# Centring gated keys times values before the scan, in a transformer block on eight cores

## The edit

1. `center_mem`, the centring product of the scanned memory, goes. `center_keys` applies the same matrix to input gate times key times value, ahead of the scan and ahead of the scaling by the keys' norms. The decay and the keys' norm are one number for a head and token, so centring goes through both. `keep_keys` copies the centred product from the bank to SBUF, with the constant scale; `scan_input` multiplies by the norms.
2. The memory now comes out of the scan centred, in SBUF. ScalarE squares it there. `keep_mem`, two copies of 256 columns scaled by `mn_w`, goes; `scale_mem` multiplies by a `mn_w` that was scaled once (`scale_weights`).
3. `scan_input`, `scan`, `mem_squares`, `sum_mem`, `scale_mem`, `center_out`, `out_squares`, `sum_out` and `scale_out` work on 256 columns (128 channels) at a time, with a semaphore count for each. The two chunks of the second centring lie in two banks.
4. The eps and scale step of every layer norm (12 of them) moves from GpSimd to VectorE (`norm_eps`). GpSimd keeps the power.
5. The identity matrix is made on GpSimd and no longer waits for the table of constants.
6. The lists of TensorE, VectorE, ScalarE and GpSimd are in a new order. The idle products are 5 more around the first transposes (`keep_clock`, 9 to 14) and as many as before later on, at other places.

```diff
-            def rstd(i, t, stat, done, ln, scale):
-                pool.wait_ge(*stat[t].at(i, 2))
+            def rstd(i, t, stat, done, ln):
+                pool.wait_ge(*stat[t].at(i, 3))
...
-                pool.tensor_scalar(ln[2][i][:, t, :], ln[1][i][:, t, 1:2], 1.0 / scale ** 2, EPS / scale ** 2, ALU.mult, ALU.add).then_inc(done[t].sem, 1)
-                pool.wait_ge(*done[t].at(i, 1))
                 pool.tensor_tensor(ln[2][i][:, t, :], ln[2][i][:, t, :], power[:, :], ALU.pow).then_inc(done[t].sem, 1)
...
+            pool.affine_select(ident, idle[:, 0:P], [[-1, P]], ALU.not_equal, 1.0, 0, 1).then_inc(ident_ready, 1)
...
-            def mem_squares(i):
+            def keep_keys(i):
                 act.wait_ge(*ctr_ps.at(i, 1))
-                act.activation(both(msq[i]), bank_c[i][:, :], ACT.Square).then_inc(mem_square.sem, 1)
-
-            def keep_mem(i, c):
-                act.wait_ge(*ctr_ps.at(i, 1))
-                act.activation(memw[i][:, c, :], bank_c[i][:, c * TOK:(c + 1) * TOK], ACT.Copy,
-                               scale=mn_w[:, c:c + 1]).then_inc(mem_kept.sem, 1)
+                act.activation(both(kvt[i]), bank_c[i][:, :], ACT.Copy, scale=KEY_SCALE).then_inc(keys_kept.sem, 1)
+
+            def mem_squares(i, c):
+                act.wait_ge(*mem_ready.at(i, c + 1))
+                act.activation(msq[i][:, c, :], memt[i][:, c, :], ACT.Square).then_inc(mem_square.sem, 1)
...
-            def center_mem(i):
-                pe.wait_ge(*mem_ready.at(i, 1))
+            def center_keys(i):
+                pe.wait_ge(*gated_kv.at(i, 1))
                 for c in range(KC):
-                    ins = centered(bank_c[i], memt[i], c)
+                    ins = pe.matmul(bank_c[i][:, c * TOK:(c + 1) * TOK], center, kvt[i][:, c, :], start=True, stop=True,
+                                    skip_group_check=True)
                 ins.then_inc(ctr_ps.sem, 1)
...
+            def center_out(i, c):
+                pe.wait_ge(*z_ready.at(i, c + 1))
+                pe.matmul(centered_columns(i, c), center, zt[i][:, c, :], start=True, stop=True,
+                          skip_group_check=True).then_inc(zctr_ps.sem, 1)
...
-            keep_clock(9)
-            turn_x(0)
+            keep_clock(11)
+            keep_clock(1)
+            turn_x(0, 0)
+            turn_x(0, 1)
+            keep_clock(2)
             project_v(0)
...
+            def norm_eps(i, t, ln, stat, scale):
+
+                dve.wait_ge(*stat[t].at(i, 2))
+                dve.tensor_scalar(ln[2][i][:, t, :], ln[1][i][:, t, 1:2], 1.0 / scale ** 2, EPS / scale ** 2, ALU.mult,
+                                  ALU.add).then_inc(stat[t].sem, 1)
...
-            def scan_input(i):
+            def scan_input(i, c):
 
                 dve.wait_ge(*rk_ps.at(i, 1))
-                dve.wait_ge(*gated_kv.at(i, 1))
-                dve.scalar_tensor_tensor(both(kvt[i]), both(kvt[i]), KEY_SCALE, bank_a[i][:, :], ALU.mult,
-                                         ALU.mult).then_inc(b_ready.sem, 1)
-
-            def scan(i):
-                dve.wait_ge(*b_ready.at(i, 1))
+                dve.wait_ge(*keys_kept.at(i, 1))
+                dve.tensor_tensor(kvt[i][:, c, :], kvt[i][:, c, :], bank_a[i][:, c * TOK:(c + 1) * TOK],
+                                  ALU.mult).then_inc(b_ready.sem, 1)
+
+            def scan(i, c):
+                dve.wait_ge(*b_ready.at(i, c + 1))
                 dve.wait_ge(*decay_ready.at(i, 1))
-                dve.tensor_tensor_scan(both(memt[i]), at[i][:, :, :, :].rearrange("p c b s -> p (c b s)"), both(kvt[i]), 0.0, ALU.mult,
-                                       ALU.add).then_inc(mem_ready.sem, 1)
+                dve.tensor_tensor_scan(memt[i][:, c, :], at[i][:, c, :, :].rearrange("p b s -> p (b s)"), kvt[i][:, c, :], 0.0,
+                                       ALU.mult, ALU.add).then_inc(mem_ready.sem, 1)
...
-            def scale_mem(i):
+            def scale_mem(i, c):
 
                 dve.wait_ge(*rm_ps.at(i, 1))
-                dve.wait_ge(*mem_kept.at(i, KC))
-                dve.scalar_tensor_tensor(both(zt[i]), both(memw[i]), ROOT_SCALE, bank_d[i][:, :], ALU.mult,
-                                         ALU.mult).then_inc(mem_scaled.sem, 1)
+                dve.wait_ge(weights_scaled, 1)
+                dve.scalar_tensor_tensor(zt[i][:, c, :], memt[i][:, c, :], mn_scale[:, c:c + 1], bank_d[i][:, c * TOK:(c + 1) * TOK],
+                                         ALU.mult, ALU.mult).then_inc(mem_scaled.sem, 1)
```

More of the change, by code:

```diff
@@ L180, in build @@
         msq, osq = (shaped(part(0, 512), by_chunk, c=KC) for _ in range(2))
-        memw, outw = (shaped(part(512, 512), by_chunk, c=KC) for _ in range(2))
+        outw = shaped(part(512, 512), by_chunk, c=KC)
         memt, og = (shaped(part(1024, 512), by_chunk, c=KC) for _ in range(2))
@@ L224, in build @@
         y_stored = plain("y_stored")
[L227 removed]
+        ln1_stat, ln1_rstd = ([signal(f"ln1_{m}{t}", per) for t in range(TT)] for m, per in (("stat", 3), ("rstd", 1)))
         xn_ready = signal("xn_ready", TT)
@@ L741, in _ @@
+            key_squares(0)
+            keep_x(1, 0)
+            spread_decay()
+            first_tap(1, 0)
+            keys_values(0)
             input_gate(0, 0)
             input_gate(0, 1)
+            keep_x(1, 1)
+            first_tap(1, 1)
+            keys_values(1)
+            conv_activation(1, 0)
             decay_gate(0, 0)
+            weight_high(0)
+            widen_mask()
+            conv_activation(1, 1)
+            keys_transposed(0)
+            query_squares(1)
             decay_gate(0, 1)
-            weight_high(0)
+            keep_keys(0)
@@ L771, in _ @@
             output_gate(0, 1)
-            widen_keys(1)
+            keep_out(0, 1)
+            decay_gate(1, 0)
+            router_high()
+            decay_gate(1, 1)
+            keep_keys(1)
             keys_transposed(1)
+            mem_squares(1, 0)
+            mem_squares(1, 1)
+            keys_again(0)
+            queries_high(0, 0)
             weight_high(6)
@@ L818, in _ @@
             expert_tanh(0, 5)
+            queries_high(1, 1)
+            weight_high(10)
+            keys_again(1)
             expert_high(0, 2)
-            queries_high(1, 1)
             maxima_transposed(1, 0)
+            expert_tanh(0, 6)
+            expert_tanh(0, 7)
             exps(1, 0)
             exps(1, 1)
-            expert_tanh(0, 6)
+            exps(1, 2)
+            exps(1, 3)
+            maxima_transposed(1, 1)
             weights_spread(0)
-            exps(1, 2)
+            expert_tanh(0, 8)
+            exps(1, 4)
+            values_out(1, 0)
             expert_high(0, 3)
-            exps(1, 3)
-            expert_tanh(0, 7)
+            exps(1, 5)
             expert_high(0, 4)
-            maxima_transposed(1, 1)
-            exps(1, 4)
-            exps(1, 5)
+            exps(1, 6)
+            exps(1, 7)
+            values_out(1, 1)
+            expert_tanh(0, 9)
             expert_high(0, 5)
[L835 to L841, removed]
             values_out(1, 2)
             values_out(1, 3)
+            expert_high(0, 6)
             expert_high(0, 7)
             expert_tanh(0, 10)
+            weight_high(11)
             expert_high(0, 8)
@@ L905, in turned, with turn_x @@
                 return ins
-            def turn_x(i):
-                for t in range(TT):
-                    pe.wait_ge(*xn_ready.at(i, t + 1))
-                    if t == 0:
-                        pe.wait_ge(consts_ready, 1)
-                    ins = turned(xn[i], bank_a[i], t)
-                ins.then_inc(xt_ps.sem, 1)
+            def turn_x(i, t):
+                pe.wait_ge(*xn_ready.at(i, t + 1))
+                if t == 0:
+                    pe.wait_ge(ident_ready, 1)
+                ins = turned(xn[i], bank_a[i], t)
+                if t == TT - 1:
+                    ins.then_inc(xt_ps.sem, 1)
             def across(out, w, x, i, ready, loaded=()):
@@ L1020, in spread_out, with sum_out @@
+            def sum_out(i, c):
+                if c == 0:
+                    pe.wait_ge(*mem_scaled.at(i, KC))
+                    pe.wait_ge(*q_eps.at(i, 1))
+                    sums_begin(bank_d[i][:, 0:TT * HEADS], e_q[i][:, :, :].rearrange("p t h -> p (t h)"))
+                pe.wait_ge(*out_square.at(i, c + 1))
+                ins = head_sums(bank_d[i][:, 0:TT * HEADS], osq[i], (c,), onto=True)
+                if c == KC - 1:
+                    ins.then_inc(out_sums.sem, 1)
             def spread_out(i):
@@ L1254, in _ @@
             project_gamma(0)
+            project_q(1)
+            turn_keys(0)
+            center_keys(0)
             spread_keys(0)
-            turn_keys(0)
-            project_q(1)
-            center_mem(0)
+            project_ig(1)
             project_k(1)
-            sum_mem(0)
-            project_ig(1)
+            sum_mem(0, 0)
+            sum_mem(0, 1)
```

(142 more changed lines are left out.)

434 lines of the change are left out of this document (207 added, 227 removed).

## The program it belongs to

```python
def _group_norm(x2d, w, b, groups, eps):            # 16 heads of 16 channels
    xg = x2d.reshape(N, groups, C // groups)
    mu = xg.mean(-1, keepdims=True)
    var = ((xg - mu) ** 2).mean(-1, keepdims=True)
    return ((xg - mu) * rsqrt(var + eps)).reshape(N, C) * w + b

# the mixer, on xn = layernorm(x)
q, k = l2norm(xn @ Wq.T), l2norm(xn @ Wk.T)          # per head
v = xn @ Wv.T
input_gate = sigmoid(x_conv @ Wig.T + b_ig)          # x_conv = silu(causal depthwise conv of xn)
gamma = sigmoid(x_conv @ Wg.T + b_g)                 # one decay for each head and token
bterm = input_gate * k * v
mem_t = gamma_t * mem_{t-1} + bterm_t                # scan over tokens
mem_n = _group_norm(mem, mn_w, mn_b, 16, eps)
out = _group_norm(mem_n * q, gn_w, gn_b, 16, eps)
x = x + (out * sigmoid(x_conv @ Wog.T + b_og)) @ Wo.T
# then cross attention on layernorm(x), with ctx_512 as keys and values,
# then 8 routed experts (top 2) and a shared one on layernorm(x)
x = x + xattn(layernorm(x), ctx_512, ctx_512)
x = x + ffn(layernorm(x))
```

## Baseline

| | |
|---|---|
| time, median of 3 runs | 142.74 us (141.87 to 162.89) |
| the profiled execution: its time, and span of its slowest core | 142.74 us, 141.0 us |
| busy TensorE (PE) | 131.2 us, 93% |
| busy VectorE (DVE) | 107.5 us, 76% |
| busy ScalarE (ACT) | 77.9 us, 55% |
| busy GpSimd (POOL) | 42.7 us, 30% |
| chain that ended last | PE 81%, DVE 8%, issue 2%, ACT 2%, DMA 2% |

### Its profile

One profiled execution on the slowest core, in us unless ns is written; L12 is line 12 of the kernel. 1 busy time (PEld: TensorE's weight loads), 2 busy tenths in 40 slices (PEclk: granted clock), 3 DMA queues, 4 the chain that ended last, 5 costly groups with the idle time before them and its releaser, 6 DMA issues.

```text
span 141.0 us, 2982 instructions; the slowest of 8 cores (139.2 to 141.0 us)
## 1 busy us (share of the span) xinstructions
PE 131.2 (93%) x999; PEld 101.7 (72%) x999; DVE 107.5 (76%) x295; ACT 77.9 (55%) x172; POOL 42.7 (30%) x83
## 2 busy tenths in 40 slices
PE   6789999999999988877999999999999999999991
PEld 2168896888966554346488868777999888988880
DVE  0549189989989799988889999957668793437892
ACT  3143847995698829997332535867334314545420
POOL 6405001000030400004103410855746436796000
PEclk9999999999999999999999999999999999999998
DMA  4999999940000000000000000000000000001012
GB/s 98 200 265 267 330 331 339 323 159 2 0 0 5 0 0 0 0 0 5 0 0 2 5 0 0 0 7 0 5 0 2 0 2 5 0 0 42 0 37 74
DMA packets 3678, 8.83 MB, mean 63 GB/s; under 512 B 560, under 2 KB 2224, under 8 KB 3664
## 3 DMA queue, kind: packets, MB, share of 16 engines
q1 hardware_dynamic: 3376, 8.41, 19.8%
q10 hardware_dynamic: 288, 0.23, 0.6%
HBM read 8.12 MB, written 0.52 MB: 61 GB/s over the span
## 4 chain that ended last, share of the span: by engine, by line
PE 81%; DVE 8%; issue 2%; ACT 2%; DMA 2%; POOL 1%; DVEq 0%; POOLq 0%
PE bank_a L892 13%; PE bank_b L892 13%; PE bank_c L1226 10%; PE bank_a L922 6%; PE bank_d L922 4%; PE bank_b L922 3%; PE bank_d L1226 3%; PE bank_b L1074 3%; PE bank_c L986 3%; PE bank_d L958 3%; PE bank_c L922 2%; PE bank_a L958 2%; DMA x_in<-in_x 2%; DVE mx L1640 2%; PE bank_a L1127 2%
## 5 line engine op out<-in xcount | busy, mean ns | idle before, releaser
L447 POOL TENSOR_TENSOR work<-work 128x256 f16<-128x256 f32 x23 | 16.4, 716 | 23.9 <-ACT work L718 23.4
L1226 PE MATMUL bank_c<-wfd_h,work 128*128 128x256 f16 x84 | 17.7, 273 | 0.0
L718 ACT ACTIVATE work<-work 128x256 f16<-128x256 f32 x27 | 11.1, 413 | 10.8 <-PE bank_d L1226 3.6
L440 POOL TENSOR_TENSOR work<-work 128x256 f32<-128x256 f32 x17 | 12.1, 729 | 6.0 <-ACT work L702 5.9
L1734 DVE SCALAR_TENSOR_TENSOR work<-work,bank_b 128x256 f32<-128x256 f32 x14 | 5.8, 414 | 6.8 <-ACT work L711 6.8
L892 PE MATMUL bank_b<-work,wfg_h 128*128 128x256 f16 x56 | 10.7, 273 | 0.2
L892 PE MATMUL bank_a<-work,wfu_h 128*128 128x256 f16 x56 | 10.7, 273 | 0.0
L892 PE MATMUL bank_a<-work,wfg_h 128*128 128x256 f16 x56 | 10.7, 272 | 0.0
L892 PE MATMUL bank_b<-work,wfu_h 128*128 128x256 f16 x56 | 10.5, 273 | 0.0
L711 ACT ACTIVATE work<-bank_a 128x256 f32<-128x256 f32 x14 | 5.3, 382 | 8.4 <-PE bank_a L892 8.4
L1435 DVE SCALAR_TENSOR_TENSOR work<-work,table 128x252 f32<-128x252 f32 (+2 forms) x12 | 5.5, 472 | 5.3 <-ACT work L569 3.5
(11 more groups left out here) (217 smaller groups left out, 370.8 us busy)
## 6 DMA issues: line engine op xcount, KB each, us to landing
stage<-in_wfg SPq DMA_DIRECT2D x2, 896.0 KB, 13.5
stage<-in_wfu SPq DMA_DIRECT2D x2, 896.0 KB, 15.4
stage<-in_wfd SPq DMA_DIRECT2D x2, 896.0 KB, 15.1
wqkv<-in_wqkv SPq DMA_DIRECT2D x2, 256.0 KB, 6.0
out_y<-x SPq DMA_DIRECT2D x4, 128.0 KB, 1.8
x_in<-in_x SPq DMA_DIRECT2D x3, 128.0 KB, 6.6
wgate<-in_wgate SPq DMA_DIRECT2D x1, 272.0 KB, 7.7
wqkv<-in_wqkv SPq DMA_DIRECT2D x2, 128.0 KB, 4.0
```

The lines of the kernel that those rows point to most:

```text
L440: pool.tensor_tensor(ff_w[k % 2][i], src, wx[i], ALU.mult).then_inc(weighted.sem, 1)
L447: pool.tensor_tensor(hid_l[k % 2][i], hidden(i, k), hid_h[k % 2][i], ALU.subtract).then_inc(hid_low.sem, 1)
L718: act.activation(hid_h[k % 2][i], hidden(i, k), ACT.Copy).then_inc(hid_high.sem, 1)
L1226: ins = pe.matmul(down_columns(i, t), h[k % 2][i][:, tile(t)], w[:, k, :], start=first and (t == 0 or i == BLOCKS - 1), stop=last, skip_gr ...
```

## Timing with the edit

Slower: a run takes 14.6% more time than it did.

The kernel with the change takes 163.09 us (median of 4 runs, 162.80 to 164.03), against 142.71 us for the kernel before: a ratio of 1.146, 95% interval 1.139 to 1.154. That is 20.4 us slower. The prediction was 141.4 us, 138.7 to 143.7.

A forecast was written before the change was run, and what follows sets the result against it. The prediction took TensorE to bound the kernel, busy throughout from 80 to 100 us. Its sum was 142.7 - 1.0 (centring and finer chunks) - 0.8 (norms) + 0.5 (full VectorE) = 141.4 us, range 138.7 to 143.7.

The forecast's parts named there:

- The experts' part can only stay as it is.: Experts' products, 80 to 100 us: TensorE is busy throughout and the products are unchanged, so new orders can only keep its time.
- a full VectorE (145.2 us): Attention of block 0: VectorE sets it, about 2.5 us of added work before 70 us comes on top; 145.2 us.
- The idle products stand under the first loads.: Start of TensorE: the five extra idle products stand ahead of the first projection, under the first loads; no cost counted.
- the centring taken off the path: Mixer chain: centring after the scan (0.97 us) and finer chunks (some 0.5) save 1.0 us for both blocks.
- the norms: Layer norms: each loses a GpSimd step of 219 ns and a handover, perhaps 0.8 us saved over four places.
- 0.5 us for VectorE: Where VectorE is full: 0.5 us of its added work counted as lost.
- VectorE's added work: On VectorE: twelve small steps, about 2.4 us at 219 ns each, and split tiles, up to 1.6 us.
- a split: VectorE tiles: 688 ns whole against at most two of 480 ns, 0.27 us more each, up to 1.6 us for six.

## Review

### Why the prediction was wrong

**The main cause.** With the change's new first 12 us, the granted clock of TensorE falls to 0.81 and stays there to the end. On the changed kernel the clock fell on all 16 pairs of neighbouring cores in four executions (at 11 to 12.5 us on every core of the profiled one), and the time was 163.1 us. With nothing of the change but its start put into the kernel before (14 idle products for 9, the identity made early on GpSimd, the first steps of ScalarE and VectorE in the new order), 27 of 32 pairs fell and the kernel took 162.5 us. With all of the change but the old idle products and the old first steps, 43 of 52 pairs kept the full clock. The median was then 142.86 us; 6 of 13 executions still took 160 to 163 us, and those in which no pair fell took 0.9988 of the kernel before (0.9961 to 1.0016). In one execution of the changed kernel with the old idle products, a core at a mean granted clock of 1.000 ended after 137.2 us and one at 0.819 after 158.3 us: the clock alone is 21.1 us.

**"The experts' part can only stay as it is."** This was the step that failed: the prediction held that new orders leave the experts' products, where TensorE is always busy, at the time they had. The products there are indeed the same and TensorE is busy throughout, 20.00 of 20 us from 80 to 100 us; but a group of 12 of them went from 1.31 to 1.57 us, at a granted clock of 0.81 in place of 1.00. The prediction took the clock of the kernel before, a mean of 0.988 to 1.000 on its cores, for a constant, and its one way to a slower time, a full VectorE (145.2 us), was not what happened.

**"The idle products stand under the first loads."** The five more of them were put at nothing. Alone they are nearly free: put into the kernel before they gave 142.74 us, ratio 0.9996 (0.9978 to 1.0014), with 2 of 44 pairs fallen. Together with the new first steps they are not. In the changed kernel, with 14 of them, all eight cores of the profiled execution did the V projection in 1.99 us, at 2.4 GHz and without a stop. In the kernel before five cores took 3.3 to 3.8 us and three 2.3 us. Taking back the idle products alone left 6 of 16 pairs fallen, taking back the first steps alone 10 of 24, both 9 of 52.

**Why half a cure doesn't show in the time.** The time is that of the slowest of four pairs. If each falls with a chance of 10 in 24, whatever the others do, an execution is free of it with (14/24) to the fourth power, 0.12. That is why four variants that spared a third to nearly two thirds of the pairs still had medians of 161 to 165 us. The mean granted clock of every core showed their effect, the median did not.

**The Trainium skill on this.** The Trainium skill, page "TensorE: Matmul & The Clock Gate", section "Part 1: The HAM clock gate", describes a peak-current limiter that sets a die's clock to 13/16, that is 0.8125, within about 5 to 20 us of a third core of the die starting dense matmuls, and holds it while the load lasts. The value (0.81) and the holding to the end agree with this case's traces. Two things differ, and there the measurements decide: here the limit came pair by pair (0.812 on cores 0 and 1 and 1.000 or 0.997 on cores 2 and 3 of the same die, in one execution), and the kernel before, with TensorE busy for 131.2 of 141.0 us on its slowest core, ran on all eight cores at a granted clock of 1.00 but for short stretches at 0.50 on some cores. Current as the cause of the fall was measured by no run here.

**The gain that was forecast.** 1.0 us was counted for the centring taken off the path, 0.8 us for the norms, less 0.5 us for VectorE: 1.3 us together. At the full clock with the old start the change gave 0.12% of 142.7 us, about 0.2 us, and its interval holds zero. How the three terms share in that was not measured: no run put the centring or the norms' step back alone. For the centring the trace suggests that the term was of the wrong kind: its product still stands in TensorE's list, and the chain passes through it at 22.79 us as it did behind the scan, at 25.32 us, in the kernel before. A product that moves from one place to another in the list of an engine that is full there takes nothing off. VectorE's added work was priced too high for each step and counted too low: an eps step took 151 ns (219 was assumed, and twelve of these are 2.6 us, not the 2.4 us of the sum), and a split cost 0.13 to 0.27 us more for a tile (0.27 was assumed), but eight tiles were split, four for each block, and not six. That is 1.8 and 1.4 us; the engine's busy time went from 107.5 to 111.9 us, so 1.2 us more lie in other steps.

**Where a gain was hidden.** With the change and the old idle products, the 20 cores that kept their clock ended at 137.0 to 140.5 us (median 138.3), against 139.1 to 141.2 us (median 140.2) for the kernel before on the same chip. With the old first steps of ScalarE and VectorE as well, nothing is left of this: 86 such cores ended at 138.5 to 141.1 us (median 140.1), against 139.1 to 141.6 us (median 140.05) for the kernel before beside them. So the 2 us on a median core come with the new start, and not with the centring, the split tiles or the later orders. In the one profiled execution with the old idle products, the cores that kept their clock and did the V projection at 2.4 GHz ended at 137.1 and 137.2 us, those that did it at 1.2 GHz at 140.4 and 140.5 us. An early upper level on all cores is not by itself what lets the clock fall: with the 14 idle products alone in the kernel before, all eight cores of the profiled execution had it, and 2 of 44 pairs fell. Nor is it needed: in the profiled execution with the old start, the four cores that fell had done the V projection in 3.2 to 3.3 us.

**What stays open.** Which of the start's two halves counts for more, and how each works. The identity from GpSimd, which lets the first transposes go without the table of constants, was never tried alone. With the loads from 10 us on held back, 24 of 24 pairs fell, at the same moment, so the loads running then are out. A pause of 0.3 us in TensorE's run of projections spared 7 of 20 pairs, so the unbroken run seems to have a part, but the work of the other engines beside it was not tried apart from it. With the whole old start 9 of 52 pairs still fell, in 6 of 13 executions, against 4 of 68, in 2 of 17, of the kernel before beside it, and in its profiled execution they fell at 23 to 24 us, not at 12. So there may be a second place, behind the start, where the new orders make a fall likelier; the counts are too small to be sure, and no run took those later steps apart. The kernel before isn't immune: 8 of its 148 pairs fell, in 5 of 37 executions, and the count differs from one group of executions to the next (0 of 52 and 4 of 28 on the same chip).

### What to carry to other kernels

Read the granted clock of every core, not only the time, before and after any change to the first microseconds of a program that runs on all cores; a median can't show a chance that works on each pair of cores. Idle products and a tighter start are no free filler: here 14 idle products cost the kernel before nothing by themselves, and 20 us together with the new first steps. And where one engine is full, ask whether a step leaves its list, not whether it leaves the chain of another engine.

### What the runs showed of the hardware that was not expected

- The granted clock of 0.81 came and stayed by pairs of neighbouring cores: in 100 executions of ten kernels no pair was ever split, and up to three pairs of four kept a mean of 0.97 or more beside one that fell.
- It came early or not at all in the profiled executions: between 11 and 15 us with any part of the new start, at 23 to 24 us with the old start, each time among the mixer's fp32 products. The cores that were past that kept 1.00 through the dense fp16 products of the experts (20.00 of 20 us busy from 80 to 100 us, 195 matmuls). That it never comes later is not shown: in two executions without a trace, a pair of the kernel before lost only some 5 and 15 us.
- It came with the loads almost at rest: with them held back, the DMA engines were at 0.86 of their time from 8 to 10 us, at 0.19 from 10 to 12 us, where the clock fell, and at 0.00 behind that, on the slowest core.
- The profile prints a clock of 1.00 for stretches at the start in which the same eight records of products take 3.78 us on one core and 1.99 us on another. At the start the products' own durations tell the level, and the clock column does not.
